# Shifts of a causal attention softmax: four 12-column transposes become one 128-column transpose of a padded tile

## The chip, the core and the metric

The kernel runs on one core of one Trainium2 chip. The core has a matrix engine (PE, which loads a stationary operand, PEld, and streams a moving operand through it), a vector engine (DVE), a scalar engine (ACT), a general engine (POOL) and a sync engine (SP) that issues all of this kernel's DMAs in program order. The metric is the device time of one execution in microseconds.

## What is computed

One layer over x of shape 16 x 1024 x 256: causal attention with 16 heads of width 16, then a feed-forward step on values rounded to 8-bit floats, each followed by a residual sum and a normalisation.

```python
q, k, v = split_heads(x @ (sigma_param / sigma * W_qkv))
att = einsum('bhqd,bhkd->bhqk', q, k) * hd ** -0.5
att = softmax(where(causal == 0, big_neg, att))
x = layernorm(x + (att @ v) @ W_proj_scaled)
x = layernorm(x + (fp8(x / input_scale) * input_scale) @ w_dq.T + bias)
```

## The kernel before

The heads of a batch are worked on four at a time: 16 batches of 4 groups, 64 groups in all. Queries and keys are split into three bfloat16 parts each, and stacked along the partitions (96 rows, `ROWS`) so that one bfloat16 matmul gives a nearly exact product. Three more rows (`STACK` = 99) hold, in the query stack, the largest score of each query, the **shift**, again in three bfloat16 parts; in the key stack they hold -1. So the scores come out of the matmul with their row maximum already subtracted, and ACT takes the exponential straight from PSUM.

A group has two halves of 512 queries. x = 1 is the second half (queries 512 to 1023), and it comes first: 8 score steps of it (key tiles 0 to 7, widths 512 x5, 384, 256, 128), then 4 of x = 0 (512, 384, 256, 128). Each step is four `a_s` matmuls (one per head, L842), four exponentials into `a_probs` (L946), and two steps later four narrow `a_pv` matmuls (L861, 32 output columns each) that multiply by V. Beside this run, for the **next** group, the jobs that find its maxima: 38 jobs `max` (L874 on PE into one of four shared banks `a_bank`, reduced by DVE at L1019 or L1024). Beside both run the projections of later batches (L892, L897) and the output projection and feed-forward of an earlier one (L906, L914, L924), which use the same four banks.

The path of a shift, for one half of a group:

- `split`: POOL (L1133 to L1140) makes three parts of the maxima in the tile `a_shift`, which holds [query, query tile, head, part].
- `shift` on PE (L883): for each of the four query tiles one transpose of 12 columns (4 heads x 3 parts) with the identity, into 12 rows of a bank.
- `shift` on DVE (L1039): a copy of 12 x 512 bfloat16 values from the bank to `a_shift_t`.
- `shift` on SP (L751): three DMAs, one per part, each moving one row of four heads x 512 into the query stack `a_q`.
- the first scores matmul of that half waits for all three (`shift_loaded`).

The order of work is fixed when the program is written: `group_events` lays the max and shift jobs between the scores in proportion to their listed costs, `weave` then puts the projection work into the gaps, and every engine walks the same list in order. The shift of x = 1 for the next group stands 33 max jobs after the start of the jobs (near the end of a group), that of x = 0 for the running group after 14 (in the middle of the x = 1 steps).

Of the kernel before, what the change touches and what calls it, by code (L numbers as in the profile page):

```python
# [44 lines left out]
ROWS = len(Q_PARTS) * HD  # L45
STACK = ROWS + 3


# [267 lines left out]
def attention_jobs():  # L316


    out = [Event("max", 1, i, 0, MAXIMA[i][2] * (MAXIMA[i][4] + 100) / 960, M_BANK) for i in range(len(MAXIMA))]
    out[0].first = out[MAXIMA_LATE].first = True  # L320
    out.insert(MAXIMA_LATE + 6, Event("shift", 1, 1, 0, 0.3, M_BANK))
    out.insert(14, Event("shift", 0, 0, 0, 0.3, M_BANK))
    return out
# [262 lines left out]
def layers_block(nc, W, A, S, T, nb):  # L586
# [33 lines left out]
    with ExitStack() as ctx:  # L620
# [8 lines left out]
        max_left = m.sb("a_max_left", [P, 2, HT, HG])  # L629
        shift = m.sb("a_shift", [P, NT, HG, 3], BF16)  # L630
        shift_t = [m.sb(f"a_shift_t{c}", [HG * 3, HALF], BF16) for c in range(2)]
        out_t = [m.sb(f"a_out_t{c}", [P, HALF]) for c in range(2)]
# [46 lines left out]
        k_ones_ready = m.sem("a_k_ones_ready")  # L679
        v_ones_ready = m.sem("a_v_ones_ready")  # L680

        p_loaded = [m.sem(f"p_loaded{h}") for h in range(2)]
# [20 lines left out]
        stack_load = 16 * 2 * 3  # L703
        shift_load = 16 * 3
        head_moves = 16 * HG
# [5 lines left out]
        with nc.Block() as block:  # L711
            @block.sync
            def _(sp):
# [15 lines left out]
                def handle(e, it):  # L729
# [16 lines left out]
                    if e.kind == "shift":  # L746

                        sp.wait_ge(free[job.bank], job.after)
                        stack = q_stack[(NG * it + u) % STACKS]
                        for part in range(3):  # L750
                            sp.dma_start(stack[ROWS + part:ROWS + part + 1, :, x * HALF:(x + 1) * HALF],  # L751
                                         shift_t[x][part:3 * HG:3, :]).then_inc(shift_loaded[x], 16)
                    group = NG * it + u
# [67 lines left out]
            def _(pe):  # L821
                def handle(e, it):
# [56 lines left out]
                    if e.kind == "shift":  # L879

                        pe.wait_ge(split_step, 4 * (2 * group + 1 - x + 1))
                        for t in range(HT):
                            last = nc.tensor.transpose(into[:].bitcast(BF16)[0:3 * HG, t * P:(t + 1) * P],  # L883
                                                       shift[:, x * HT + t, :, :].rearrange("p h k -> p (h k)"),
                                                       W["ident_b"][:])
                        last.then_inc(full, 1)
                    if e.kind == "p_qk":
# [30 lines left out]
                    if e.kind == "f_ff":  # L918
# [8 lines left out]
                        last.then_inc(full, 1)  # L927

                run(handle)

# [70 lines left out]
            def _(dve):  # L1001
                def handle(e, it):
# [31 lines left out]
                    if e.kind == "shift":  # L1034
                        dve.wait_ge(full, job.number + 1)
                        if not start_of_all:

                            dve.wait_ge(shift_loaded[x], shift_load * group)
                        nc.vector.tensor_copy(shift_t[x][:], bank[job.bank][:].bitcast(BF16)[0:3 * HG, 0:HALF]  # L1039
                                              ).then_inc(free[job.bank], 1)  # L1040
# [55 lines left out]
            def _(pool):  # L1096
                def handle(e, it):
# [21 lines left out]
                    if e.kind == "split":  # L1119
# [11 lines left out]
                        tiles = slice(x * HT, (x + 1) * HT)  # L1131
                        part = [shift[:, tiles, :, i] for i in range(3)]
                        nc.gpsimd.tensor_copy(part[0], row_max[:, tiles]).then_inc(split_step, 1)  # L1133
# [40 lines left out]
                    if e.kind == "f_pull":  # L1174
                        pool.wait_ge(pushed_ready, 2 * n + x + 1)
                        nc.gpsimd.tensor_tensor(x_q[:, piece, :], scaled[:, piece, :], magic[:, piece, :],
                                                ALU.subtract).then_inc(xq_ready, 1)

                for i in range(2):
                    last = nc.gpsimd.memset(v_ones[i][:, :, :, HD:2 * HD], 1.0)  # L1180
# [71 lines left out]
```

## Time and profile before

| | us |
|---|---|
| median of 3 runs | 2564.51 (2561.58 to 2570.32) |
| the profiled execution | 2567.55 |
| its span, first to last instruction | 2565.8 |
| PE busy | 2385.4 (93%) |
| DVE busy | 1973.0 (77%) |
| ACT busy | 1812.0 (71%) |
| POOL busy | 1148.0 (45%) |

The granted clock of PE was 0.973 of full over the span. The profile's own chain of work (followed back from the last instruction to what released each step) lies on PE for 67% of the span. A matmul's time in the profile runs from its start to its modelled end, so the ends of neighbours overlap; what a matmul really takes from PE is read from one start to the next.

### The profile page before, as it was taken

Reading aid. Unit: us, or ns where it says so; the run is one execution under the profiler, and the core shown is the slowest. Engines: PE = TensorE matmul, PEld = TensorE weight load, DVE = VectorE, ACT = ScalarE, POOL = GpSimd, SP = SyncE. Lnnn points to the kernel's source line nnn. Section 1 sums busy time; section 2 is a strip of 40 time slices with the busy share of each in tenths; the row PEclk is TensorE's granted clock in tenths of the full one; section 3 lists DMA queues with packets and bytes.
Section 4 is the critical chain, followed back from the end, with each engine's and each line's share of the span. In section 5 each row is a group of like instructions: output and inputs, shape, how many; then the busy total and the mean of one; then the engine's idle time right before and its main releaser. Section 6 shows DMA issues by size and latency. Waiting matters only on the chain.

```text
span 2565.8 us, 50342 instructions
## 1 busy us (share of the span) xinstructions
PE 2385.4 (93%) x15892; PEld 1124.3 (44%) x15892; DVE 1973.0 (77%) x6695; ACT 1812.0 (71%) x4228; POOL 1148.0 (45%) x1938
## 2 busy tenths in 40 slices
PE   4599999999999999999999999999999999998983
PEld 3344444444444444444444444444444444433332
DVE  2477778888888888888888888887888888887842
ACT  3176677777777777777777777777777777767662
POOL 1123344444455444444544444455444445534353
PEclk8799999999999999999999999999999999999996
DMA  2555454546555554555455456545554555444311
GB/s 88 128 116 121 114 123 103 126 108 149 119 127 122 117 116 113 140 129 126 115 129 117 110 128 134 126 122 129 119 104 125 130 133 117 111 101 87 80 48 38
DMA packets 219225, 294.20 MB, mean 115 GB/s; under 512 B 64720, under 2 KB 165328, under 8 KB 206672
## 3 DMA queue, kind: packets, MB, share of 16 engines
q1 hardware_dynamic: 218960, 290.98, 49.8%
q8 instruction: 128, 2.10, 0.4%
q14 instruction: 137, 1.12, 0.2%
HBM read 186.52 MB, written 84.93 MB: 106 GB/s over the span
## 4 chain that ended last, share of the span: by engine, by line
PE 67%; DVE 9%; ACT 9%; DMA 4%; issue 4%; POOL 3%; SPq 1%; ACTq 0%; DVEq 0%; POOLq 0%
PE a_pv L861 17%; PE a_s L842 17%; PE a_bank L874 15%; PE a_bank L892 7%; PE a_bank L897 4%; ACT a_probs L946 4%; PE a_bank L906 4%; PE a_bank L924 3%; DVE p_left L1049 3%; DMA a_sums<-a_out_t 2%; DVE a_masked L1019 2%; DVE a_row_part L1024 2%; ACT p_parts L957 2%; ACT f_y L990 1%; PE a_bank L883 1%
## 5 line engine op out<-in xcount | busy, mean ns | idle before, releaser
L946 ACT ACTIVATE a_probs<-a_s 128x512 f32<-128x512 f32 (+3 forms) x3072 | 1387.6, 493 | 425.7 <-PE a_s L842 404.6
L1019 DVE CUSTOM_DVE_ANT_0 a_masked<-a_bank,w_causal 128x128 f32<-128x128 f32 (+3 forms) x2048 | 908.8, 484 | 155.5 <-PE a_bank L874 153.5
L842 PE MATMUL a_s<-a_q,a_k 99*128 99x512 bf16 (+3 forms) x3072 | 987.4, 332 | 33.0 <-ACT a_probs L946 25.1
L874 PE MATMUL a_bank<-a_k,a_q 96*128 96x512 bf16 (+3 forms) x3072 | 828.2, 329 | 46.0 <-DMA a_q<-scratch_qk 20.8
L1024 DVE TENSOR_REDUCE a_row_part<-a_bank 128x1 f32<-128x512 f32 x1024 | 666.1, 681 | 121.9 <-PE a_bank L874 118.6
L861 PE MATMUL a_pv<-a_probs,a_v 128*32 128x512 f32 (+3 forms) x6144 | 659.5, 501 | 7.4 <-POOL a_probs L1116 7.1
L1116 POOL TENSOR_SCALAR_AFFINE_SELECT a_probs<-a_probs 128x512 f32<-128x512 f32 x512 | 327.7, 640 | 750.2 <-ACT a_probs L946 749.3
L842 PEld LDWEIGHTS a_s<-a_q,a_k 99*128 99x128 bf16 x3072 | 288.7, 97 | 689.3 <-ACT a_probs L946 495.3
L874 PEld LDWEIGHTS a_bank<-a_k,a_q 96*128 96x128 bf16 x3072 | 289.8, 99 | 262.6 <-issue 28.1
L892 PE MATMUL a_bank<-p_xt,w_qk 128*128 128x256 f32 x1024 | 275.4, 394 | 32.2 <-DVE p_left L1049 18.1
L1148 POOL TENSOR_TENSOR p_parts<-p_left,p_parts 128x256 bf16<-128x256 f32 x256 | 176.8, 691 | 258.1 <-ACT p_parts L961 258.1
L1049 DVE TENSOR_TENSOR p_left<-a_bank,p_parts 128x256 f32<-128x256 f32 x256 | 106.6, 416 | 160.6 <-ACT p_parts L957 160.2
L861 PEld LDWEIGHTS a_pv<-a_probs,a_v 128*32 128x32 f32 x6144 | 121.5, 108 | 241.0 <-issue 163.8
L892 PEld LDWEIGHTS a_bank<-p_xt,w_qk 128*128 128x128 f32 x1024 | 193.1, 197 | 61.5 <-DVE p_left L1049 21.5
L1143 POOL TENSOR_TENSOR a_out_t<-a_out_t,a_inv_wide 128x512 f32<-128x512 f32 x128 | 163.8, 1279 | 63.0 <-DMA a_inv_wide<-scratch_inv 62.5
L961 ACT ACTIVATE p_parts<-p_left 128x256 bf16<-128x256 f32 x256 | 107.5, 420 | 107.3 <-DVE p_left L1049 107.2
L957 ACT ACTIVATE p_parts<-a_bank 128x256 bf16<-128x256 f32 x256 | 98.8, 386 | 109.1 <-PE a_bank L892 95.1
L906 PE MATMUL a_bank<-w_proj,f_ot 128*128 128x256 f32 x512 | 133.4, 385 | 12.7 <-DMA f_ot<-a_out_t 12.7
L897 PE MATMUL a_bank<-w_v,p_xt 128*128 128x256 f32 x512 | 133.3, 383 | 0.4 <-DVE p_left L1049 0.3
L906 PEld LDWEIGHTS a_bank<-w_proj,f_ot 128*128 128x128 f32 x512 | 98.3, 193 | 36.6 <-issue 13.7
L924 PE MATMUL a_bank<-w_ffn,f_xqt 128*128 128x256 bf16 x768 | 107.9, 279 | 2.6 <-ACT f_xqt L982 2.5
L897 PEld LDWEIGHTS a_bank<-w_v,p_xt 128*128 128x128 f32 x512 | 97.1, 192 | 23.0 <-DVE p_left L1049 2.4
(87 smaller groups left out, 1677.2 us busy)
## 6 DMA issues: line engine op xcount, KB each, us to landing
scratch_qk<-p_parts SPq DMA_DIRECT2D x96, 512.0 KB, 4.1
a_inv_wide<-scratch_inv SPq DMA_DIRECT2D x512, 64.0 KB, 2.1
a_k<-scratch_qk SPq DMA_DIRECT2D x64, 384.0 KB, 5.6
a_q<-scratch_qk SPq DMA_DIRECT2D x64, 384.0 KB, 7.1
p_xt<-batch_transposed SPq DMA_DIRECT2D x32, 512.0 KB, 6.0
scratch_v<-p_v SPq DMA_DIRECT2D x32, 512.0 KB, 3.5
a_k<-scratch_qk SPq DMA_DIRECT2D x64, 256.0 KB, 7.7
a_q<-scratch_qk SPq DMA_DIRECT2D x64, 256.0 KB, 8.2
```

The lines of the kernel that those rows point to most:

```text
L842: nc.tensor.matmul(s_ps[(HG * s + h) % S_BANKS][:, 0:cols], k_stack[buf][0:STACK, h, kt * P:(kt + 1) * P], q_stack[buf][0:STACK, h, first: ...
L861: last = nc.tensor.matmul(pv_ps[32 * h:32 * h + 32, at:at + cols], v_ones[u % 2][:, kt, h, :], probs[s % PROBS][:, h, 0:cols], start=kt == ...
L874: last = nc.tensor.matmul(into[:, i * n:(i + 1) * n], q_stack[buf][0:ROWS, h0 + i, qt * P:(qt + 1) * P], k_stack[buf][0:ROWS, h0 + i, k0:k ...
L892: last = nc.tensor.matmul(into[:, 0:COLS], W["qk"][:, c, g, :], p_x_t[h][:, c, cols], start=c == 0, stop=c == KC - 1)
L897: last = nc.tensor.matmul(into[:, 0:D], p_x_t[h][:, c, x * P:(x + 1) * P], W["v"][:, c, :], start=c == 0, stop=c == KC - 1)
L906: last = nc.tensor.matmul(into[:, 0:D], f_o_t[b % 2][:, c, at:at + P], W["proj"][:, c, :], start=c == 0, stop=c == KC - 1)
L924: last = nc.tensor.matmul(into[:, 0:D], x_qt[:, c, x * P:(x + 1) * P], W["ffn"][:, part, c, :], start=(c, part) == (0, 0), stop=(c, part) ...
L946: nc.scalar.activation(probs[s % PROBS][:, h, 0:cols], s_ps[(HG * s + h) % S_BANKS][:, 0:cols], ACT.Exp, scale=SCALE).then_inc(exp_done, 1)
L1019: last = nc.vector.tensor_tensor_reduce(out=masked[job.bank][:, i * cols:(i + 1) * cols], in0=from_bank[:, i * cols:(i + 1) * cols], in1=W ...
L1024: last = nc.vector.tensor_reduce(to, from_bank[:, 0:heads * cols].rearrange("p (h k) -> p h k", h=heads), AX.X, ALU.max)
L1049: nc.vector.tensor_tensor(p_left[x % 2][:], bank[made.bank][:, 0:COLS], p_parts[:, 0, x // 2, x % 2 * COLS:x % 2 * COLS + COLS], ALU.subtr ...
L1116: nc.gpsimd.affine_select(out=block_, in_=block_, compare_op=ALU.is_ge, fill=0.0, base=0, pattern=[[0, HG], [1, P]], channel_multiplier=-1 ...
```

## The change

The tile `a_shift` becomes [query, half, 128 columns], of which 48 are used (4 heads x 3 parts x 4 query tiles, in this order) and 80 stay zero from a single memset at the start. PE transposes all 128 columns at once, in one matmul for each half of a group. DVE copies 48 x 128 values instead of 12 x 512. SP moves the result by head: four DMAs, each from 12 rows of 128 values to three rows of 512. PE waits once, ahead of its first matmul of this block, for the memset. The listed cost of a shift job falls from 0.3 to 0.15, which moves other jobs.

```diff
+SHIFTS = 3 * HG * HT
...
-    out.insert(MAXIMA_LATE + 6, Event("shift", 1, 1, 0, 0.3, M_BANK))
-    out.insert(14, Event("shift", 0, 0, 0, 0.3, M_BANK))
+    out.insert(MAXIMA_LATE + 6, Event("shift", 1, 1, 0, 0.15, M_BANK))
+    out.insert(14, Event("shift", 0, 0, 0, 0.15, M_BANK))
...
-        shift = m.sb("a_shift", [P, NT, HG, 3], BF16)
-        shift_t = [m.sb(f"a_shift_t{c}", [HG * 3, HALF], BF16) for c in range(2)]
+        shift = m.sb("a_shift", [P, 2, P], BF16)
+        shift_t = [m.sb(f"a_shift_t{c}", [SHIFTS, P], BF16) for c in range(2)]
...
+        shift_cleared = m.sem("a_shift_cleared")
...
-        shift_load = 16 * 3
+        shift_load = 16 * HG
...
-                        for part in range(3):
-                            sp.dma_start(stack[ROWS + part:ROWS + part + 1, :, x * HALF:(x + 1) * HALF],
-                                         shift_t[x][part:3 * HG:3, :]).then_inc(shift_loaded[x], 16)
+                        for head in range(HG):
+                            sp.dma_start(stack[ROWS:STACK, head, x * HALF:(x + 1) * HALF],
+                                         shift_t[x][3 * HT * head:3 * HT * (head + 1), :]).then_inc(shift_loaded[x], 16)
...
-                        for t in range(HT):
-                            last = nc.tensor.transpose(into[:].bitcast(BF16)[0:3 * HG, t * P:(t + 1) * P],
-                                                       shift[:, x * HT + t, :, :].rearrange("p h k -> p (h k)"),
-                                                       W["ident_b"][:])
-                        last.then_inc(full, 1)
+                        nc.tensor.transpose(into[:].bitcast(BF16)[:, 0:P], shift[:, x, :], W["ident_b"][:]
+                                            ).then_inc(full, 1)
...
+                pe.wait_ge(shift_cleared, 1)
...
-                        nc.vector.tensor_copy(shift_t[x][:], bank[job.bank][:].bitcast(BF16)[0:3 * HG, 0:HALF]
+                        nc.vector.tensor_copy(shift_t[x][:], bank[job.bank][:].bitcast(BF16)[0:SHIFTS, 0:P]
...
-                        part = [shift[:, tiles, :, i] for i in range(3)]
+                        by_part = shift[:, x, 0:SHIFTS].rearrange("p (h k t) -> p k t h", h=HG, k=3)
+                        part = [by_part[:, i] for i in range(3)]
...
+                nc.gpsimd.memset(shift[:], 0.0).then_inc(shift_cleared, 1)
```

What stands in a row on PE around the shift of x = 0, in the middle of a group (the 28th): `a_s` are scores, `a_pv` the product with V, `a_bank<-a_k,a_q` a max job. Before:

```order
L842 MATMUL a_s<-a_q,a_k 128x512
L874 MATMUL a_bank<-a_k,a_q 128x512
L861 MATMUL a_pv<-a_probs,a_v 32x512 x4
L842 MATMUL a_s<-a_q,a_k 128x512
L874 MATMUL a_bank<-a_k,a_q 128x512
L842 MATMUL a_s<-a_q,a_k 128x512
L874 MATMUL a_bank<-a_k,a_q 128x512
L906 MATMUL a_bank<-w_proj,f_ot 128x256 x2
L842 MATMUL a_s<-a_q,a_k 128x512
L883 MATMUL a_bank<-w_ident_b,a_shift 12x128 x4
L874 MATMUL a_bank<-a_k,a_q 128x512
```

Now:

```order
L844 MATMUL a_s<-a_q,a_k 128x512
L863 MATMUL a_pv<-a_probs,a_v 32x512 x4
L844 MATMUL a_s<-a_q,a_k 128x512
L876 MATMUL a_bank<-a_k,a_q 128x512 x2
L844 MATMUL a_s<-a_q,a_k 128x512
L905 MATMUL a_bank<-w_proj,f_ot 128x256 x2
L844 MATMUL a_s<-a_q,a_k 128x512
L876 MATMUL a_bank<-a_k,a_q 128x512
L884 MATMUL a_bank<-w_ident_b,a_shift 128x128
L876 MATMUL a_bank<-a_k,a_q 128x512
```

The max job that stood ahead of the `a_pv` matmuls is now behind them and the next scores, and the last one before the shift has moved to stand directly ahead of it; the shift keeps its place among the scores and its number in the list of jobs. The same move of one max job past `a_pv` occurs at two more places of a group.

What stands in a row on SP at the end of a group, around the shift of x = 1 for the next one (`a_sums` gathers the softmax sums, `f_ot` takes finished outputs, `a_k` and `a_q` from `scratch_qk` are the stacks of a later group). Before:

```order
L758 DMA a_sums<-a_out_t 128x1x16
L751 DMA a_q<-a_shift_t 1x4x512 x3
L781 DMA f_ot<-a_out_t 16x512 x4
L574 DMA a_k<-scratch_qk 48x1x4096
L576 DMA a_q<-scratch_qk 48x1x4096
```

Now:

```order
L760 DMA a_sums<-a_out_t 128x1x16
L753 DMA a_q<-a_shift_t 3x4x128 x4
L783 DMA f_ot<-a_out_t 16x512 x4
L575 DMA a_k<-scratch_qk 48x1x4096
L577 DMA a_q<-scratch_qk 48x1x4096
```

Only the shift's own DMAs differ there: four in place of three, with the same neighbours.

## Rows read from the trace of the kernel before

**Rows 1.** The page: busy time by engine, and the chain that ended last.
```profile
PE 2385.4 (93%) x15892; PEld 1124.3 (44%) x15892; DVE 1973.0 (77%) x6695; ACT 1812.0 (71%) x4228; POOL 1148.0 (45%) x1938
...
PE 67%; DVE 9%; ACT 9%; DMA 4%; issue 4%; POOL 3%; SPq 1%; ACTq 0%; DVEq 0%; POOLq 0%
```

**Rows 2.** Timeline of PE around an x = 0 shift: start, duration, instruction.
```profile
1036.21 0.38 PE L842 MATMUL a_s<-a_q,a_k 99*128 99x512 bf16 x1
1036.52 0.39 PE L883 MATMUL a_bank<-w_ident_b,a_shift 128*12 128x128 bf16 x4
1036.84 0.39 PE L874 MATMUL a_bank<-a_k,a_q 96*128 96x512 bf16 x1
1037.07 0.38 PE L842 MATMUL a_s<-a_q,a_k 99*128 99x512 bf16 x1
```

**Rows 3.** Timeline of PE around eight full-width transposes (feed-forward), 6 us later.
```profile
1042.37 0.33 PE L842 MATMUL a_s<-a_q,a_k 99*128 99x384 bf16 x1
1042.54 0.61 PE L914 MATMUL a_bank<-w_ident_b,f_xq 128*128 128x128 bf16 x8
1042.98 0.27 PE L842 MATMUL a_s<-a_q,a_k 99*128 99x256 bf16 x1
```

**Rows 4.** The chain in order of time: first and last whole piece of L883.
```profile
145.24 0.32 PE a_bank L883 x4
...
2423.27 0.32 PE a_bank L883 x4
```

**Rows 5.** Groups by form: line, shapes, count | busy us, mean ns | idle before.
```profile
L1039 DVE COPY a_shift_t<-a_bank 12x512 bf16<-12x512 bf16 x128 | 51.4, 401 | 12.2 <-PE a_bank L883 12.2
...
L1180 POOL MEMSET a_v<- 128x512 f32 x2 | 1.0, 526 | 3.0 <-POOLq L109 3.0
L189 DVE COPY wu_wide<-wu 128x128 f32<-128x128 f32 x4 | 0.6, 221 | 0.0
```

**Rows 6.** Timeline, shift of x = 1 ahead of an odd group: DVE, SP, PE.
```profile
1127.09 0.39 PE L883 MATMUL a_bank<-w_ident_b,a_shift 128*12 128x128 bf16 x4
...
1127.88 0.41 DVE L1039 COPY a_shift_t<-a_bank 12x512 bf16<-12x512 bf16 x1
...
1128.32 1.89 SPq L751 DMA_DIRECT2D a_q<-a_shift_t  x3
...
1131.66 0.38 PE L842 MATMUL a_s<-a_q,a_k 99*128 99x512 bf16 x1
```

**Rows 7.** Timeline, the same ahead of an even group.
```profile
1016.98 0.41 DVE L1039 COPY a_shift_t<-a_bank 12x512 bf16<-12x512 bf16 x1
...
1017.42 1.88 SPq L751 DMA_DIRECT2D a_q<-a_shift_t  x3
...
1022.01 0.38 PE L842 MATMUL a_s<-a_q,a_k 99*128 99x512 bf16 x1
```

**Rows 8.** Two starts that waited for the shift: SP, then PE with its idle time.
```profile
308.78 1.88 SPq L751 DMA_DIRECT2D a_q<-a_shift_t  x3
...
312.33 0.39 PE L842 MATMUL a_s<-a_q,a_k 99*128 99x512 bf16 x1 [0.46 <-DMA a_q<-a_shift_t]
...
2460.00 1.89 SPq L751 DMA_DIRECT2D a_q<-a_shift_t  x3
...
2463.03 0.39 PE L842 MATMUL a_s<-a_q,a_k 99*128 99x512 bf16 x1 [0.73 <-DMA a_q<-a_shift_t]
```

**Rows 9.** DMA issues: KB each, median us from issue to landing.
```profile
f_ot<-a_out_t SPq DMA_DIRECT2D x512, 32.0 KB, 2.0
...
scratch_inv<-a_inv SPq DMA_DIRECT2D x128, 8.0 KB, 2.9
```

**Rows 10.** Timeline of SP and PE around an x = 0 shift.
```profile
1039.62 3.23 SPq L751 DMA_DIRECT2D a_q<-a_shift_t  x3
...
1047.83 0.38 PE L842 MATMUL a_s<-a_q,a_k 99*128 99x512 bf16 x1
```

**Rows 11.** The chain in order of time, ahead of an even group's shift.
```profile
1015.63 0.20 DVE a_masked L1019
1015.83 0.20 issue
1016.03 0.09 DVE a_row_max L1019
```

## The prediction

> **What bounds the kernel now.** I read the page first, for the chain and the busy shares: the chain lies on PE for 67% of the span, and PE is busy for 93% of it [rows 1]. So a microsecond taken from PE is worth nearly a microsecond wherever the chain is on PE, and nothing elsewhere. Then I read the timeline of PE around a shift, start to start, since the busy times of matmuls overlap; then the chain in order of time, to count the shifts that lie on it; and last the timelines of DVE, SP and PE ahead of the starts of halves, because the change adds a DMA exactly there.
>
> **What the change takes from PE.** Four narrow transposes start at 1036.52 and the next max matmul at 1036.84: 0.32 us. The scores matmul ahead of them starts at 1036.21, 0.31 before them, where the one behind starts 0.23 after its 512-column neighbour (1036.84 to 1037.07) [rows 2]. So entering the narrow form costs about 0.09, and the whole shift 0.09 + 0.32 = 0.41 us. Full-width transposes show no such entry or exit: eight of them fit between 1042.54 and 1042.98, 0.055 each, and the 384-column scores ahead of them took 0.17 [rows 3], in proportion to the 0.23 for 512. One full-width transpose should then cost 0.055 us, and the saving is 0.41 - 0.055 = 0.355 us a shift. If only three transposes went and both steps at the edges stayed, it would be 3 x 0.055 = 0.165; I take 0.355, because the full-width form of the very same operation stands in rows 3 without the edges.
>
> The Trainium skill (TensorEngine Tiling, Key Properties) says that changing the tiling mode drains the engine, and that holds for the 12-column form among 128-column neighbours. By that rule the two edges go with the narrow form, as the trace of rows 2 against rows 3 has it; without it the saving would be the 0.165 above.
>
> The chain has 83 whole pieces of L883 at 0.32 [rows 4], where the first and the last stand, of 128 shifts. The others lie where PE waits for something else: ahead of an even group the chain runs on DVE through the masked maxima until 1016.12, just where the narrow transposes stand [rows 11], so their time there is already hidden. 83 x 0.355 = **29.5 us** gained. The ends are 83 x 0.165 = 14 and, if every shift counted, 128 x 0.355 = 45.
>
> **DVE.** The copy of 12 x 512 took 401 ns [rows 5]. The new one is 48 x 128; the nearest row of that width is a copy of 128 x 128 at 221 ns [rows 5], so about 0.22, 0.18 less. That is 128 x 0.18 = 23 us of DVE work, but DVE is busy for only 77% [rows 1] and rarely on the chain. I count nothing for it in the sum except where it brings the shift to SP sooner; all of it would be worth at most 2 or 3 us, the 9% that the chain spends on DVE.
>
> **POOL and the start.** The four small operations on POOL keep their number and their 16 elements per partition; only the stride they write with changes, which I price at nothing. The memset is of 256 bfloat16 columns beside 512 columns of 32 bits in 526 ns [rows 5], so at most 0.5 us, once, on a POOL that has nothing urgent then. All of PE's list is queued behind that wait, but its first matmul must wait for the load of x anyway. Nothing.
>
> **The order.** At three places of a group a max job moves behind the four `a_pv` matmuls. DVE gets it later by about the length of these, and the next scores come earlier by one matmul of 0.22. PE does the same work, no place of the shift among the scores changes, and four banks absorb one job. I price it at nothing, with 5 us either way in the range.
>
> **What the change adds on SP.** This is the half of the account that matters. Three DMAs of a shift occupy SP for 1.89 us, 0.63 from one to the next [rows 6]. A fourth makes it 2.52. For x = 0 there is room: the last issue ends at 1042.85 and the half starts at 1047.83 [rows 10]. For x = 1 there are two cases that alternate.
>
> Ahead of an **odd** group the copy ends at 1128.29, SP issues from 1128.32 to 1130.21, and the first scores start at 1131.66, without an idle time of PE [rows 6]. The last DMA was issued at about 1129.6, so it landed within 2.06 us. Where PE did wait, it landed 2.24 us after the last issue began (308.78 + 1.88 - 0.59 = 310.07, to 312.33, with the 0.59 a single issue) and 1.73 us after (2461.30 to 2463.03) [rows 8]. The moves of 32 KB land in 2.0 [rows 9]. I take 1.85.
>
> With the change: the copy starts at 1127.88 as before, since DVE, not PE, set that start (PE had ended at 1127.48); it ends at 1128.10; the fourth issue begins at 1128.13 + 3 x 0.63 = 1130.02 and lands at 1131.87. PE, 0.355 ahead, is ready at 1131.30. So it waits 0.57 us where it did not wait before (0.45 with a landing in 1.73, 0.96 with 2.24). Behind the waiting scores stands everything on PE, and ACT has nothing to do either, so this is on the chain in full. Distances from copy to scores between 3.0 and 3.8 us occur ahead of 33 of the 64 groups, nearly all of them odd; I count 30: 30 x 0.57 = **17 us** given back (ends 30 x 0.45 = 13.5 and 30 x 0.96 = 29).
>
> Ahead of an **even** group the scores come at 1022.01, 4.62 us after the copy ends at 1017.39 [rows 7]. The same sum needs 0.03 + 1.89 + 1.85 = 3.77 us. No wait, with 0.85 and the shorter copy to spare.
>
> **The sum.** -29.5 + 17 = **-12.5 us**. Against the profiled execution of 2567.55 that is 2555.0; the median of the runs lay 3.0 below that execution, so I predict 2552 us, half a per cent faster. A measurement of this kernel can tell about 0.3%, 7.7 us, from no change; below 2556.8 is faster, above 2572.2 slower.
>
> **The rivals.**
>
> *The wait does not come.* If DVE, no longer held for 0.18 in each copy, reaches the copy earlier by 0.4, or the small DMA lands sooner than 1.5 us, the odd groups keep their start. Then all of the 29.5 stays, 2535; with the shifts that are off the chain as well, 2520. For it: PE's faster pace feeds DVE earlier too. Against it: the copy's start in rows 6 is set by DVE's queue.
>
> *The gain is used up.* With a landing of 2.24 us as in the first wait of rows 8 the odd groups lose 29 us, the gain is 29.5, and the time is 2564: no change. The same comes out if the edges of the narrow form stay (14 gained against 17 lost less the slower PE, 2564 or a little above). The start of odd groups would then be set wholly by DVE, SP and the DMA.
>
> *The small packets land late, and it is slower.* Each DMA now moves 12 packets of 256 bytes instead of 4 of 1024. The one row of small packets, the store of inverses in 8 KB from 128 rows, lands in 2.9 us against 2.0 for the larger pieces [rows 9], though it goes to HBM and has many more packets. With 2.9 the odd groups wait 1.62 us, 30 x 1.62 = 49, the even ones just begin to wait (0.03 + 1.89 + 2.9 = 4.82 against 4.62 + 0.18), and the sum is 49 - 29.5 = +19: 2584. An issue that takes 0.9 instead of 0.63 does the same. It decides from a landing of about 2.3 us on, or an issue of 0.75. Against it: 12 packets are a tenth of 128, and both ends lie on the chip's own memory.
>
> The Trainium skill (DMA: Bandwidth & Descriptors, Specifications) asks for at least 512 bytes in a transfer and warns of read-modify-write below that, which speaks against this change; the same page, in the section on why small descriptors are slow, limits the penalty to HBM. By the first sentence this rival would be the likeliest, by the second it falls away. No row of this case shows a small move within the chip's memory with its landing.
>
> **Chances.** The forecast 0.42, of which 0.05 lies above 2556.8; no wait 0.20; used up 0.21; slower 0.17, all of it beyond 2572. That makes faster 0.57, same 0.26, slower 0.17. The range has to reach to the no-wait case without the extreme of 2520, and into the slower one, as its chance and the unknown order ask: 2528 to 2580.
>
> **What would show each step.** The pieces of L883's successor should be 0.06 start to start, with the scores ahead of them at 0.22 for 512 columns. The new copy should take 0.2 to 0.25, the four issues 2.5. The first scores of x = 1 should wait for the DMA from the shift some 30 times at 0.5 to 0.6 each, where rows 8 show it rarely; none should appear for x = 0. PE busy should fall by about 128 x 3 x 0.22 = 84 us in the profile's overlapping count, far more than the time does. The prediction is wrong if landings are over 2.3 us, if PE's waits for ACT grow by what the transposes gave, or if the moved max jobs make PE wait for banks.

## The result, and the profile after

| | before | after |
|---|---|---|
| median of 6 runs each, same chip | 2563.24 us (2560.05 to 2570.32) | 2593.14 us (2587.96 to 2601.23) |
| ratio after / before | | 1.0115 (95%: 1.0097 to 1.0134) |
| span of the profiled execution | 2565.8 | 2591.7 |

The changed kernel is 1.15% slower, about 30 us, where 12.5 us less were forecast; 2593 lies above the whole range of 2528 to 2580. The granted clock hardly moved (0.971 after, 0.973 before). The page of the kernel after, busy time and then the chain's shares by engine:

```profile
PE 2361.8 (91%) x15508; PEld 1115.3 (43%) x15508; DVE 1953.1 (75%) x6695; ACT 1819.5 (70%) x4228; POOL 1164.4 (45%) x1939
...
PE 49%; DVE 14%; DMA 11%; ACT 9%; SPq 7%; issue 5%; POOL 2%; ACTq 0%; DVEq 0%; POOLq 0%
```

Against [rows 1] PE does 24 us less work and DVE 20 us less, and the kernel is slower all the same. PE's share of the chain fell from 67% to 49%; DVE, DMA and SP took its place, SP alone going from 1% to 7%. POOL does 16 us more: the three of its operations that write the new layout take 43 ns longer each and the one that reads it 10 ns, 0.14 us a shift.

**On PE the change does what it should.** The chain of work in order of time (start, us, what) at a shift of x = 0:

```profile
1126.68 0.22 PE a_bank L876
1126.90 0.06 PE a_bank L884
1126.95 0.22 PE a_bank L876
1127.17 0.22 PE a_s L844
```

The single transpose takes 0.06 us where the block of [rows 2] took 0.32, and its neighbours stand at 0.22: the steps at the edges of the narrow form are gone. The instructions by line after, for the shift's DMAs and its copy (duration min/median/max in ns), and who waited for the DMAs (us, times):

```profile
L753 SPq DMA_DIRECT2D a_q<-a_shift_t x512: 697/710/1307, 120.3 to 2496.0; - x171
L1039 DVE COPY a_shift_t<-a_bank x128: 199/208/217, 120.0 to 2493.4; 48x128 bf16<-48x128 bf16 x128
...
  PEld a_s L844: 27.0, 33
  PE a_s L844: 15.1, 30
```

The same view of the DMAs before:

```profile
L751 SPq DMA_DIRECT2D a_q<-a_shift_t x384: 570/584/1321, 124.3 to 2468.1; - x192
...
  PEld a_s L842: 2.6, 4
  PE a_s L842: 1.4, 3
```

The copy is 208 ns, half of [rows 5]. But an **issue** of the new form takes 710 ns on SP, where one of the old form took 584: the move is not only one more, each is longer. PE's matmuls now wait 30 times for the shift where they waited 3 times.

**A regular odd group.** Timelines of DVE, SP and PE after, answering to [rows 6]:

```profile
1445.34 0.21 DVE L1039 COPY a_shift_t<-a_bank 48x128 bf16<-48x128 bf16 x1
...
1445.58 3.06 SPq L753 DMA_DIRECT2D a_q<-a_shift_t  x4
...
1449.74 0.39 PE L844 MATMUL a_s<-a_q,a_k 99*128 99x512 bf16 x1 [0.65 <-DMA a_q<-a_shift_t]
```

Four issues take 3.06 us (0.75 from one start to the next, with 0.04 between them, and the first a little longer), and the scores start 1.10 us after the last one ends. That is 1.80 from the start of the last issue, and it is 1.79 to 1.81 at all thirty waits, so the landing is as forecast. PE stands idle for 0.65 here; over the thirty waits the mean is 0.50.

From the starts of the first x = 1 scores of each group one reads the period. In groups 8 to 56 of the kernel before, even to odd takes 35.51 us and odd to even 38.63, nearly without exception. After it is 35.90 and 38.27 in a regular pair: 74.17 instead of 74.14. Splitting the spans' difference of 25.9 us by stretch of the program:

| stretch | before | after | difference |
|---|---|---|---|
| up to the start of group 0 | 132.4 | 128.2 | -4.2 |
| groups 0 to 8 | 296.3 | 310.9 | +14.6 |
| groups 8 to 56 | 1781.6 | 1796.3 | +14.7 |
| groups 56 to 63 | 252.7 | 256.4 | +3.7 |
| last group and tail | 102.8 | 99.8 | -3.0 |

By the sum of the medians (+0.12 a pair) the 24 pairs of groups 8 to 56 account for only 2.9 of their 14.7. The other 11.9 come from single starts that fall late. Ten of the 24 odd starts are 0.4 to 2.1 us late, 10.3 us in all (two in the kernel before, 0.8 us); eleven of the even ones are 0.2 to 1.2 late, 5.8 us in all (three before, 1.3 us). The late odd starts come by another way than the wait that was forecast.

**The second way: finished outputs.** The waits of the kernel after (who, for what: us in total, times, longest):

```profile
DVE a_row_part L1024 <- PE a_bank L876: 194.8, 269, 22.7
...
POOL a_out_t L1144 <- DMA a_inv_wide<-scratch_inv: 115.0, 69, 7.0
...
DVE a_inv L1044 <- DMA a_sums<-a_out_t: 53.4, 36, 9.7
...
ACT a_out_t L951 <- DMA f_ot<-a_out_t: 31.8, 19, 3.2
...
PE a_bank L876 <- DVE a_row_part L1024: 27.2, 40, 3.8
```

And of the kernel before:

```profile
POOL a_out_t L1143 <- DMA a_inv_wide<-scratch_inv: 62.5, 52, 7.0
...
DVE a_inv L1044 <- DMA a_sums<-a_out_t: 46.3, 30, 9.7
...
PE a_bank L874 <- DVE a_row_part L1024: 12.1, 30, 0.4
...
ACT a_out_t L951 <- DMA f_ot<-a_out_t: 2.0, 3, 1.3
```

ACT evacuates an `a_pv` result into `a_out_t` (L951). It may do so only when the moves of the tile's last contents (`f_ot`, on SP) have landed. That wait has gone from 2.0 to 31.8 us. The chain of an irregular odd start, after, and ACT's wait in it:

```profile
1139.17 4.79 DMA f_ot<-a_out_t
1143.96 0.02 issue
...
1144.05 0.61 ACT a_out_t L951
...
1144.67 0.64 SPq L760
...
1145.36 0.81 SPq L753
...
1147.71 1.75 DMA a_q<-a_shift_t
...
1149.51 0.39 PE a_s L844
```

```profile
1144.05 0.60 ACT L951 ACTIVATE a_out_t<-a_pv 128x512 f32<-128x512 f32 x1 [2.61 <-DMA f_ot<-a_out_t]
```

Read upwards: the scores at 1149.51 wait for the shift, whose four moves stand on SP behind the move of the softmax sums (L760), which waits for ACT's evacuation, which waited for `f_ot`. PE is held up on the way as well: its next scores (1145.08) wait 1.72 us for ACT's exponentials, which stand behind the evacuation. Of the ten late odd starts nine, with 9.9 us, follow such a wait of ACT of 1.3 to 3.2 us; in the groups whose odd start is on time that wait is at most 1.13. And `f_ot` is late mainly because SP came to it late; its landing, 4.79 us after the last issue, adds 0.8 (3.97 before). SP's timeline of this group, which starts at 1112.18:

```profile
1127.18 2.04 SPq L771 DMA_DIRECT2D a_inv_wide<-scratch_inv  x4
...
1131.35 4.01 SPq L753 DMA_DIRECT2D a_q<-a_shift_t  x4
...
1136.94 2.82 SPq L783 DMA_DIRECT2D f_ot<-a_out_t  x4
```

The same in the kernel before, in the corresponding group, which starts at 1096.15:

```profile
1109.18 1.72 SPq L769 DMA_DIRECT2D a_inv_wide<-scratch_inv  x4
...
1113.07 3.23 SPq L751 DMA_DIRECT2D a_q<-a_shift_t  x3
...
1117.90 2.83 SPq L781 DMA_DIRECT2D f_ot<-a_out_t  x4
```

From the group's start to the first `f_ot` it was 21.75 us and is 24.76. Of the 3.0 us, 2.0 were there already at the load of the inverses (15.00 after the group's start, 13.03 before), and 0.8 is the shift of x = 0, 4.01 instead of 3.23: the very shift for which no wait was forecast, and whose own scores indeed never wait. This is one of the late groups; by the medians of the table below `f_ot` comes 1.0 us later.

The 2.0 us at the load of the inverses are a landing too. SP waits there for the store of the inverses, 6.9 us instead of 5.0, though that store was issued only 0.16 later (7.59 after the group's start, 7.43 before). Over the even groups its landing takes 6.7 us after, 6.3 before and 5.3 in the kernel with one move (below), by the medians; and the bulk loads of the next stacks, issued ahead of it on SP, begin 0.93 after the group's start, 0.05 ahead of it and 0.90 ahead of it. So what the shift of x = 1 costs SP moves these loads, and the landing behind them moves with them; that the one is the cause of the other isn't shown by a run.

### The profile page after: what moved, and what is told of

Read it like the earlier page. It is cut to its first block, busy times and chain, and to the rows that moved or that the text cites. A ratio compares the mean times of both kernels' runs of the same rounds, so it can differ in the third digit from the quotient of the medians.

```text
span 2591.7 us, 49704 instructions
## 1 busy us (share of the span) xinstructions
PE 2361.8 (91%) x15508; PEld 1115.3 (43%) x15508; DVE 1953.1 (75%) x6695; ACT 1819.5 (70%) x4228; POOL 1164.4 (45%) x1939
## 3 DMA queue, kind: packets, MB, share of 16 engines
q14 instruction: 138, 1.13, 0.2%
## 4 chain that ended last, share of the span: by engine, by line
PE 49%; DVE 14%; DMA 11%; ACT 9%; SPq 7%; issue 5%; POOL 2%; ACTq 0%; DVEq 0%; POOLq 0%
PE a_s L844 13%; PE a_pv L863 13%; PE a_bank L876 10%; PE a_bank L891 6%; DMA a_sums<-a_out_t 6%; DVE a_masked L1019 6%; ACT a_probs L946 4%; PE a_bank L896 4%; SPq L753 3%; DVE p_left L1049 3%; PE a_bank L905 2%; DVE a_row_part L1024 2%; DMA a_q<-a_shift_t 2%; DMA f_ot<-a_out_t 2%; ACT p_parts L957 2%
## 5 line engine op out<-in xcount | busy, mean ns | idle before, releaser
L844 PE MATMUL a_s<-a_q,a_k 99*128 99x512 bf16 (+3 forms) x3072 | 999.7, 333 | 64.5 <-ACT a_probs L946 42.6
L876 PE MATMUL a_bank<-a_k,a_q 96*128 96x512 bf16 (+3 forms) x3072 | 804.1, 329 | 73.5 <-DVE a_row_part L1024 27.2
L844 PEld LDWEIGHTS a_s<-a_q,a_k 99*128 99x128 bf16 x3072 | 294.1, 97 | 734.0 <-ACT a_probs L946 520.4
L905 PE MATMUL a_bank<-w_proj,f_ot 128*128 128x256 f32 x512 | 133.8, 386 | 12.4 <-DMA f_ot<-a_out_t 12.4
```

The costliest lines, as they stand in the source:

```text
L844: nc.tensor.matmul(s_ps[(HG * s + h) % S_BANKS][:, 0:cols], k_stack[buf][0:STACK, h, kt * P:(kt + 1) * P], q_stack[buf][0:STACK, h, first: ...
L876: last = nc.tensor.matmul(into[:, i * n:(i + 1) * n], q_stack[buf][0:ROWS, h0 + i, qt * P:(qt + 1) * P], k_stack[buf][0:ROWS, h0 + i, k0:k ...
L905: last = nc.tensor.matmul(into[:, 0:D], f_o_t[b % 2][:, c, at:at + P], W["proj"][:, c, :], start=c == 0, stop=c == KC - 1)
```

## The experiments

The theory behind all of them: the time sits on SP, in the issues of a shift's moves, by their number and by their length. The rivals are the new order of the max jobs, the landing of 256-byte pieces, and the transposes giving back what they save. The table gathers what the runs below are compared by: the median time, the pair's period (sum of the medians of even to odd and odd to even, groups 8 to 56), what the 24 pairs took beyond 24 such periods, groups 0 to 8, and the median offset of the first `f_ot` issue from an even group's start. All but the first two columns come from one profiled execution each; that of the order alone took 2582.2, 14 us above its median, and that of wide, one move 2535.2, 7 below.

| kernel | median us | ratio (95%) | pair | beyond | groups 0-8 | `f_ot` |
|---|---|---|---|---|---|---|
| before | 2563 to 2567 | 1 | 74.14 | 2.2 | 296.3 | 22.85 |
| after | 2593.1 | 1.0115 (1.0097-1.0134) | 74.26 | 14.1 | 310.9 | 23.89 |
| order alone | 2568.4 | 1.0017 (1.0002-1.0032) | 74.14 | 2.6 | 305.5 | 22.90 |
| change, old order | 2589.2 | 1.0091 (1.0075-1.0107) | 74.37 | 10.7 | 304.4 | 24.20 |
| four moves alone | 2589.6 | 1.0089 (1.0071-1.0107) | 74.73 | 5.7 | 302.6 | 23.79 |
| wide transposes alone | 2552.5 | 0.9945 (0.9929-0.9960) | 73.63 | 4.3 | 296.1 | 22.16 |
| one part split in two | 2577.6 | 1.0051 (1.0036-1.0066) | 74.39 | 5.0 | 296.0 | 23.60 |
| one move | 2553.5 | 0.9953 (0.9941-0.9965) | 74.13 | 0.0 | 290.5 | 20.41 |
| wide, one move | 2542.1 | 0.9900 (0.9886-0.9914) | 73.53 | 0.3 | 289.1 | 20.39 |
| change, moves on POOL | 2601.6 | 1.0136 (1.0119-1.0152) | 73.68 | 24.6 | 293.6 | 22.43 |
| change, three moves | 2559.9 | 0.9977 (0.9964-0.9990) | 73.57 | 6.3 | 299.8 | 22.82 |
| change, one inverse load | 2597.8 | 1.0131 (1.0118-1.0144) | 74.69 | 4.0 | 306.6 | 22.73 |
| wide, one move, one inverse load | 2548.1 | 0.9934 (0.9918-0.9949) | 73.54 | 0.3 | 291.7 | 20.27 |

**The order alone**, in the kernel before:

```diff
-    out.insert(MAXIMA_LATE + 6, Event("shift", 1, 1, 0, 0.3, M_BANK))
-    out.insert(14, Event("shift", 0, 0, 0, 0.3, M_BANK))
+    out.insert(MAXIMA_LATE + 6, Event("shift", 1, 1, 0, 0.15, M_BANK))
+    out.insert(14, Event("shift", 0, 0, 0, 0.15, M_BANK))
```

> The kernel before with the listed cost of a shift at 0.15 in place of 0.3, so with the changed kernel's order of jobs, and with the old four transposes, the old copy and the old three DMAs. Theory S (the loss comes from SP: an issue of the shift's new DMAs takes 0.71 us where the old took 0.59, and there are four of them in place of three, which makes every shift 1.15 us longer on SP): no difference that can be told, 2558 to 2569 us. Theory O (the loss comes from the order: a maximum that stood ahead of the four a_pv matmuls now stands behind them, and on DVE behind the reciprocal that waits for a_sums): 15 to 30 us slower, 2578 to 2593.

Measured 2568.4, +4 us, and the interval only just leaves 1. The pairs don't change. The profiled execution, the slowest of the twelve, has a span 14.7 us above that of the kernel before, with +9.2 in groups 0 to 8 and +6.5 in groups 56 to 63; how the 4 us of the median are spread isn't shown. PE's waits for a bank grew from 12.1 to 17.9 us, the longest from 0.4 to 2.9. How that comes about can be seen in the same stretch of the kernel after, by its chain:

```profile
286.51 11.13 DMA a_sums<-a_out_t
...
297.67 0.04 DVE a_inv L1044
...
297.84 0.64 DVE a_row_part L1024
...
298.52 0.50 PE a_bank L876
```

The small move of the sums has seven bulk loads of the stacks issued just ahead of it and lands 11 us later; DVE's reciprocal waits for it, a max reduction stands behind the reciprocal, and PE's next max job waits for that bank. PE waits 3.8 us there. The order alone has the same place, with a landing of 10.0 and a wait of PE of 1.54; in the kernel before the landing is 10.0 as well, and PE waits 0.50 and 0.26. So where a max job moved behind the reciprocal, more of the wait reaches PE.

**The change with the old order**: the two costs back at 0.3 in the kernel after.

> The changed kernel with the listed cost put back to 0.3, so with the old order of jobs and everything else of the change. Theory S: as slow as the changed kernel, 2585 to 2598 us. Theory O: the gain of the one transpose shows, less the wait at the odd starts (measured in the changed kernel as 0.5 to 0.65 us about 30 times): 2550 to 2566.

Measured 2589.2: 23 of the change's 30 us are left without the new order. What it adds here, 4 us by the medians and 6 by the ratios, is within the two intervals. The order is not the main cause.

**The four moves alone**, in the kernel before, narrow transposes and old copy kept:

```diff
-                        for part in range(3):
-                            sp.dma_start(stack[ROWS + part:ROWS + part + 1, :, x * HALF:(x + 1) * HALF],
-                                         shift_t[x][part:3 * HG:3, :]).then_inc(shift_loaded[x], 16)
+                        for head in range(HG):
+                            sp.dma_start(stack[ROWS:STACK, head, x * HALF:(x + 1) * HALF],
+                                         shift_t[x][3 * head:3 * (head + 1), :]).then_inc(shift_loaded[x], 16)
```

> The kernel before with the shift moved by head, in four DMAs of three rows of 512 each, and nothing else changed: the narrow transposes, the copy of 12 x 512 and the old order stay. Theory S: the whole loss with none of the gain on PE, some 25 us worse than the changed kernel if an issue takes 0.71 here too, 2605 to 2625 us; if an issue stays at 0.59 because the pieces are whole rows, SP gains only 0.6 us a shift and it is 2575 to 2595. Theory O: only the odd starts wait, 2565 to 2580.

```profile
L751 SPq DMA_DIRECT2D a_q<-a_shift_t x512: 639/654/1268, 120.9 to 2494.5; - x171
```

Measured 2589.6, +24 us, with one more DMA a shift and nothing else touched. Here the pieces are 1024 bytes long, as before, so small pieces aren't needed for the loss. It stayed below the 2605 to 2625 of the theory, which had taken an issue at 0.71: an issue of three rows takes 654 ns, 70 more than one of one row. PE's matmuls wait 23 times, and ACT waits 23.2 us for `f_ot`.

**The wide transposes alone**, four padded to 128 columns, in the kernel before:

```diff
-        shift = m.sb("a_shift", [P, NT, HG, 3], BF16)
+        shift = m.sb("a_shift", [P, NT, P], BF16)
...
-                            last = nc.tensor.transpose(into[:].bitcast(BF16)[0:3 * HG, t * P:(t + 1) * P],
-                                                       shift[:, x * HT + t, :, :].rearrange("p h k -> p (h k)"),
-                                                       W["ident_b"][:])
+                            last = nc.tensor.transpose(into[:].bitcast(BF16)[:, t * P:(t + 1) * P],
+                                                       shift[:, x * HT + t, :], W["ident_b"][:])
```

> The kernel before with its four transposes padded from 12 to 128 columns, and nothing else changed (the copy takes the same 12 x 512 values, the three DMAs and the order stay). If entering and leaving the narrow form costs 0.09 us each, the scores ahead of the transposes are followed by them after 0.22 instead of 0.31 and the four take 0.23 instead of 0.32: 83 x 0.19 = 16 us faster, 2545 to 2552 us. If the edges do not depend on the width, no difference.

Measured 2552.5, faster than the kernel before on the same chip by 12 us (medians) or 14 (ratio), with the same number of transposes and ten times the columns; 16 were expected. The pair loses 0.51 us. The block takes 0.22 us instead of 0.32, and the matmul ahead of it 0.22 instead of 0.31: 0.19 a shift, edges included. So the narrow form itself costs time, and PE's half of the change is real.

**One part split in two**: four moves, but each of one row as before.

```diff
-                        for part in range(3):
-                            sp.dma_start(stack[ROWS + part:ROWS + part + 1, :, x * HALF:(x + 1) * HALF],
-                                         shift_t[x][part:3 * HG:3, :]).then_inc(shift_loaded[x], 16)
+                        for part, h0, heads in ((0, 0, HG), (1, 0, HG), (2, 0, 2), (2, 2, 2)):
+                            sp.dma_start(stack[ROWS + part:ROWS + part + 1, h0:h0 + heads, x * HALF:(x + 1) * HALF],
+                                         shift_t[x][3 * h0 + part:3 * (h0 + heads):3, :]).then_inc(shift_loaded[x], 16)
```

> The kernel before with its third DMA of a shift cut in two (two heads each), so four DMAs with the old whole-row pieces, the old transposes, copy and order. It asks whether the number of issues is enough for the loss. Theory S (time on SP): an issue stays at about 0.59 us, so SP gains 0.63 a shift where the by-head form gained about 0.88 and cost 25 us: 18 us slower, 2578 to 2588. Rival P (what costs is the by-head shape with three rows on three DMA engines, which lands later): no difference from before, 2560 to 2568.

```profile
L751 SPq DMA_DIRECT2D a_q<-a_shift_t x512: 556/583/1322, 121.6 to 2476.9; - x171
```

Measured 2577.6, +11 to +13 us, just below the 2578 to 2588 of the theory and clear of "no difference". The count alone, at 583 ns each, costs half of what the moves by head cost. The other half goes with their shape: each issue is longer (4 x 0.07 = 0.28 us a shift), and the scores start 1.74 to 1.78 us after the last issue's start, where here they start after 1.62 to 1.66 at four of six waits. This is the one run that tells number from shape, and both count; between a longer issue and a later landing it doesn't decide.

**One move**: the rows in the order part, head, so that all twelve go in one DMA; narrow transposes kept.

```diff
-        shift = m.sb("a_shift", [P, NT, HG, 3], BF16)
+        shift = m.sb("a_shift", [P, NT, 3, HG], BF16)
...
-                        for part in range(3):
-                            sp.dma_start(stack[ROWS + part:ROWS + part + 1, :, x * HALF:(x + 1) * HALF],
-                                         shift_t[x][part:3 * HG:3, :]).then_inc(shift_loaded[x], 16)
+                        sp.dma_start(stack[ROWS:STACK, :, x * HALF:(x + 1) * HALF],
+                                     shift_t[x][:]).then_inc(shift_loaded[x], 16)
```

> The kernel before with the rows of a shift ordered by part, then head, so that one DMA of 12 rows moves all of it; narrow transposes, copy and old order stay. SP is relieved of about 1.2 us a shift. Theory S, if the time follows SP in this direction too: 10 to 25 us faster, 2540 to 2554. Rival: in the kernel before the last start of a DMA had just enough room, so nothing waits for SP in the repeating groups and only the first groups gain: 2554 to 2563.

```profile
L750 SPq DMA_DIRECT2D a_q<-a_shift_t x128: 772/819/1262, 119.5 to 2453.2; - x128
```

Measured 2553.5, -12 us. One issue of 0.82 replaces 1.89 us on SP. The pair's period is the old one, since PE set it there; the gain is in groups 0 to 8 (-5.8), in the irregular pairs (-2.2), of which none is left, and in the stretch ahead of group 0 (-5.6), which varies between 126.8 and 133.8 us from profile to profile. `f_ot` is issued 2.4 us sooner and ACT never waits for it. It is the same experiment as the last one with its sign turned, and it shows that SP's issues already cost time in the kernel before.

**Wide transposes and one move together**, the two edits above in one kernel.

> Four full-width transposes, the copy of 12 x 512, and one DMA of 12 rows a shift, in the old order: the gain on PE without the loss on SP. From the wide transposes alone (12 us faster) and what the single move gives: 2530 to 2548 us under theory S, 2545 to 2552 if the single move gives nothing.

The chain's pieces of the transposes in one pair of groups:

```profile
1019.42 0.23 PE a_bank L883 x4
...
1035.65 0.23 PE a_bank L883 x4
...
1053.68 0.23 PE a_bank L883 x4
```

Measured 2542.1, ratio 0.9900: **the fastest of all, 24 us below the kernel before and 51 below the change**. Both gains add up (14 + 12), PE holds 69% of the chain, and no scores matmul waits for a shift. Three of a pair's four shifts lie on the chain. Against the one-move kernel odd to even falls from 38.63 to 38.43 and even to odd from 35.50 to 35.11, so one shift and two shifts pay their 0.19 to 0.20 in full.

**The change with its moves issued by POOL** instead of SP:

```diff
-                            sp.dma_start(stack[ROWS:STACK, head, x * HALF:(x + 1) * HALF],
+                            pool.dma_start(stack[ROWS:STACK, head, x * HALF:(x + 1) * HALF],
```

> The changed kernel with the four DMAs of a shift issued by POOL in place of SP; everything else of the change stays. Theory S: SP is freed of the shift, so the gain on PE should show, 2530 to 2550 us, if POOL can issue without holding up the causal masks that PE waits for. If POOL's own issues are slow or stand ahead of the masks, it takes the place of SP as the wait: 2590 or more.

```profile
L1140 POOL DMA_DIRECT2D a_q<-a_shift_t x512 | 286.6, 565 | 381.8 <-DVE a_shift_t L1032 361.6
```

Measured 2601.6, slower still. With SP relieved the regular pair falls to 73.68 and groups 0 to 8 to 293.6, as the theory wants. But POOL waits 362 us for the copies with its own work queued behind, and groups 56 to 63 take 283.3 instead of 256.4, with single starts waiting 5.9 and 9.0 us for the shift. SP's load is confirmed as a cause, and POOL's queue is no cure.

**The change with three of its four moves**; the last head's shifts are left out and stay zero.

```diff
-                        for head in range(HG):
+                        for head in range(HG - 1):
                             sp.dma_start(stack[ROWS:STACK, head, x * HALF:(x + 1) * HALF],
```

> The changed kernel without the fourth move of each shift: the shifts of the last head of every group stay zero in the query stack (cleared once at the start), so this run leaves out a part of the computation and its time counts only as a measure of SP. PE, DVE and ACT do all the work of the changed kernel. Theory S: SP spends 3 x 0.75 = 2.25 us on a shift, 0.33 more than before instead of 1.1, and most of the loss goes while the gain on PE stays: 2548 to 2566 us. If the shape of the moves or the single transpose's own place is the cause, it stays near 2590.

Measured 2559.9, ratio 0.9977. Taking away one move of 0.73 us a shift gives back 33 us of the change: more than all that it had lost. All else of it (transpose, copy, layout, order, 256-byte pieces, longer issues) together is worth -6 us against the kernel before. PE's matmuls wait 3 times, as before the change.

**The change with one inverse load.** SP fetches the inverses of a half with one DMA of 128 rows instead of four of 32, away from the shift's own path:

```diff
-                        for head in range(HG):
-                            sp.dma_start(inv_wide[x][2 * HD * head:2 * HD * head + 2 * HD, :],
-                                         S["inv"][group, x, head * HALF:(head + 1) * HALF].partition_broadcast(2 * HD)
-                                         ).then_inc(inv_loaded[x], 16)
+                        sp.dma_start(inv_wide[x][:],
+                                     S["inv"][group, x].rearrange("(h f) -> h f", h=HG).unsqueeze(1)
+                                     .to_broadcast([HG, 2 * HD, HALF])).then_inc(inv_loaded[x], 16)
```

> The changed kernel, complete, with SP relieved at another place: the inverses of the softmax sums, four DMAs of 32 rows a half, are fetched by one DMA of 128 rows. That takes about 1.3 us off SP per half, as much as the new moves of the shift add (1.1 us). Theory S: SP's length is the cause and where it is saved matters little, 2535 to 2560 us. Rival: only the time directly between the copy and the first scores counts (the wait at the odd starts), and then it stays slower than before, 2575 to 2592, since this relief lies elsewhere.

```profile
POOL a_out_t L1143 <- DMA a_inv_wide<-scratch_inv: 235.0, 92, 8.5
...
ACT a_out_t L950 <- DMA f_ot<-a_out_t: 1.3, 1, 1.3
```

Measured 2597.8, no gain, where a plain reading of the theory (less time on SP, less time in all) promises one. Part of it did come: `f_ot` is issued 1.2 us sooner, ACT hardly waits for it, and the irregular pairs shrink from 14.1 to 4.0. But the one load, written with the four heads as its outer size, lands later than the four: 5.35 us after its issue, where the last of four has landed 3.50 us after the first issue (medians). It has 3.7 packets in flight on the average for 4.3 us, where the four loads have 6.4 for 2.0. POOL's wait for it doubles from 115 to 235 us, and the scores wait for the shift 47 times. So the run isn't clean: it changes a landing as well as SP, and it came out above both of its forecasts. What falls is that SP's total time is all that matters. What stands is the time on SP between a copy and the scores, and ahead of `f_ot`.

**The fastest kernel with the same single load.**

> The best kernel so far (four wide transposes, one move a shift, 2542 us) with the inverses fetched by one DMA as well. If SP still holds something up there, 2525 to 2538 us; if it is free by now, 2538 to 2545.

Measured 2548.1, above both forecasts, and 6 us (medians) to 9 us (ratios) slower than without. POOL's wait for the inverses is 120.1 us against 30.6. With SP no longer short, the late landing is what shows of that edit.

## Why the prediction was wrong, step by step

- **The transposes, 29.5 us: right in kind, somewhat large.** 0.06 for the one transpose, 0.22 for its neighbours: the 0.355 a shift is there. Odd to even, where one shift stands in PE's path, the period fell by 0.36, to the digit. By the 83 pieces 2.6 of a pair's four shifts should pay, 0.92 us. Where four wide transposes save 0.19 a shift, 2.7 pay alone (0.51) and 3 over the one-move kernel (0.60), so the count of pieces was a fair guide there. Of the whole 0.355 two shifts pay at most: the undisturbed pairs of the change with three moves take 73.44, 0.70 less than 74.14. In the change itself the regular pair has 0.62 of it, and the wait takes it back. The Trainium skill says that a change of the tiling mode drains the engine (TensorEngine Tiling, Key Properties); whether the 12-column form is such another mode no run here shows, but the edges do go with the narrow form, 12 to 14 us at an equal number of transposes.
- **DVE's copy: right**, 0.208 for 0.22. **POOL:** the memset took 0.31 us, inside its bound; the stride, priced at nothing, costs 0.14 us a shift.
- **The order, 0 plus or minus 5: inside its bound**, +4, but by a path that was not named, through the reciprocal in the first groups. That "four banks absorb one job" holds only while DVE's list doesn't stall.
- **The issues on SP, four at 0.63: mis-sized.** 0.63 was the interval of the old form, carried over to another form without a row. It is 0.75. The sum from copy to odd scores was 0.03 + 1.89 + 1.85 = 3.77; measured 4.18, and the 0.4 between them are all issue (2.36 instead of 1.89 to the start of the last one), the landing being 1.80. The prediction itself had set 0.75 as the point from which its slower rival decides, and gave the rival 0.17.
- **The wait at odd starts, 0.57 thirty times, 17 us: thirty times, 15.1 us** (0.50 in the mean, 0.65 in a regular group), so nearly right, by luck: two errors cancel. The landing came 0.4 later; but the copy moved 0.24 sooner together with PE, which the prediction had held fixed. In a regular pair the result is: PE sooner by 0.26 and 0.36, less a wait of 0.65, so +0.03, where -0.92 + 0.53 (the 17 us over 32 pairs) was forecast. Taking the gain of every shift and the wait apart was wrong here, since what PE saves ahead of a waited start only lengthens that wait.
- **"For x = 0 there is room", "even groups: no wait": true for their scores (but for two waits at groups 60 and 62), and the failed step.** The question asked was who waits for the shift. Not asked was what stands behind it on SP. There stand the loads of the stacks, the sums and `f_ot`, for which ACT waits, and then the next shift. This path wasn't in the sum at all. Nine late odd starts behind it have 9.9 us of groups 8 to 56; of the 14.6 in groups 0 to 8 one move fewer on SP takes 11.2 away (299.8 against 310.9). Four moves without anything else of the change cost 24 us, and the change without its fourth move costs nothing (-6).
- **The rivals.** "Small packets land late" falls: the landing in 256-byte pieces is within 0.1 us of that in 1024-byte pieces, and four moves with 1024-byte pieces cost 24 us. The Trainium skill sets 512 bytes as the least for the full rate, with read-modify-write below it (DMA: Bandwidth & Descriptors, Specifications); these moves of 256-byte pieces show no such loss. They agree with its section "Why small descriptors are slow (HBM only)", by which moves within the chip's memory don't suffer this. The rival's other half, a longer issue, came true at its threshold, and its 2584 was the nearest of the times named.
- **PE busy, -84 us: wrong, it is -24.** [rows 2] shows four transposes as one piece of 0.39, since their times overlap; one takes 0.22, and 128 x 0.17 = 22.
- **A slip in the rival's sum.** An issue of 0.9 does not do "the same" as a landing of 2.9: it adds 3 x 0.27 = 0.81 to the wait of 0.57, where the landing adds 1.05.

**What stays open.** The change with three moves has a pair of 73.57, hardly below that of the wide transposes with the old copy (73.63), though each of its transposes saves 0.16 more: why a second and third shift don't pay in full there isn't shown. No run separates what the loss in groups 0 to 8 owes to the moves and what to the order (+8.1 with the old order; +9.2 with the order alone, in an execution 14 us above its median; +14.6 together). The eleven late even starts weren't followed. And the store of the inverses lands later when the bulk loads ahead of it begin later, but no run moves the one without the other.

## What to carry to other kernels

Each DMA here costs its queue an issue, 0.4 to 0.9 us by its form: count the issues between the last producer and the tightest wait, take the issue time from a row of the same form or bound it, and follow what stands behind them on that queue to the next engine that waits. When a rearrangement makes one engine cheaper and adds a DMA to another's queue, look for the layout that gives one DMA; here the order part, head did, for 12 us alone and 24 with the wide transposes, against a loss of 30. The Trainium skill's advice to coalesce many small transfers into one (DMA: Bandwidth & Descriptors, Rules for kernel authors) is what the one-move runs bear out, with the price on SP's side: 0.82 us once instead of 1.89 or 3.06. The single load of the inverses is the counterexample: it saves SP time and lands 1.9 us later. So after joining moves look at the landing too.

## What the runs showed of the hardware

- The issue of a DMA on SP depends on its form: 0.58 us for one row of four pieces of 1024 bytes, 0.65 for three rows of 1024, 0.71 for three rows in 256-byte pieces from twelve, 0.82 for twelve rows of 1024 to three rows of four. On POOL the 0.71 form takes 0.565 (its mean).
- Moves within the chip's memory in 256-byte pieces land nearly as soon as those in 1024-byte pieces: 1.75 us from the start of the issue (the scores start at 1.80), against 1.70 for three rows and 1.67 for one (medians).
- One load of 128 rows from HBM, with an outer size of four, has 3.7 packets in flight and lands 5.35 us after its issue; four of 32 rows have 6.4 and have landed 3.50 after the first issue. POOL's waits for it go from 115 to 235 us.
- A move of 8 KB issued behind seven bulk loads lands 11 us later (a_sums at 286.51), 10 us in the kernel before.
- Four 12-column transposes cost 0.41 us of PE with their edges, four of 128 columns 0.22, one of 128 columns 0.06.
